# Routing stage three chunks deep, bias parts made ahead of attention, first gather moved up, four banks for the experts' first product

## The diff under test

In `finish`, three chunks are projected ahead and not two (three pairs of PSUM banks). VectorE's order becomes `projected(u)`, `normed(u-1)`, `parameters(u-2)`. The logits of a chunk go to the free end of a bank, and ScalarE copies them to SBUF before the next chunk. The bias parts are made in a small stage ahead of attention. The low part of the first expert's w1, and the gather of the first expert's rows, move from `experts` to the end of `finish`. In `experts`, the first product has four PSUM banks, and the buffer of hidden values lies in the memory of `fT`.

```diff
 def finish(k, ps, fT):
+        YB = 3
+        lg, kept = sb("logits", [P, NT, E]), k.sem("s8_logits_kept")
-            return k.tile_out(ps[:, 2 * (u % 2):2 * (u % 2) + 2], j)
+            return k.tile_out(ps[:, 2 * (u % YB):2 * (u % YB) + 2], j)
+        here = ps[:, 7, CW:CW + TC * E]
...
         @block.sync
-            sp.wait_ge(stored, 16 * (NCH + 2))
+            sp.wait_ge(meta_stored, 32)
+            sp.sem_inc(rows_written, 1)
+            sp.wait_ge(stored, 16 * NCH)
...
         @block.tensor
-            pe.wait_ge(init, 4)
+            pe.wait_ge(init, 1)
             def project(u):
-                if u >= 2:
-                    pe.wait_ge(y_ready, TC * (u - 1))
+                if u >= YB:
+                    pe.wait_ge(y_ready, TC * (u - YB + 1))
...
             def logits(u):
                 if u:
-                    pe.wait_ge(xT_ready, DM * u)
+                    pe.wait_ge(kept, u)
...
-            project(0)
-            project(1)
+            for u in range(YB):
+                project(u)
             for u in range(NCH):
-                if u + 2 < NCH:
-                    project(u + 2)
+                if u + YB < NCH:
+                    project(u + YB)
                 logits(u)
...
         @block.scalar
                 act.wait_ge(turned, u + 1)
-                if u:
-                    act.wait_ge(logits_ready, u)
                 for m in range(DM):
-                    nc.scalar.activation(xT[:, m, :], ps[:, 4 + m, 0:CW], ACT.Copy).then_inc(xT_ready, 1)
+                    nc.scalar.activation(xT[:, m, :], ps[:, 6 + m, 0:CW], ACT.Copy).then_inc(xT_ready, 1)
+                act.wait_ge(logits_ready, u + 1)
+                nc.scalar.activation(lg[:, TC * u:TC * u + TC, :], here.rearrange("p (t e) -> p t e", e=E),
+                                     ACT.Copy).then_inc(kept, 1)
...
         @block.gpsimd
-            inverse_root(rs, ve, var, rstd, 0)
-            inverse_root(rs, ve, var, rstd, 1)
-            for u in range(NCH):
-                inverse_root(hrs, hve, var2, rstd2, u)
-                if u + 2 < NCH:
-                    inverse_root(rs, ve, var, rstd, u + 2)
+            for u in range(NCH + 1):
+                if u < NCH:
+                    inverse_root(rs, ve, var, rstd, u)
+                if u >= 1:
+                    inverse_root(hrs, hve, var2, rstd2, u - 1)
+            pool.wait_ge(rows_written, 1)
+            pool.wait_ge(picked, 1)
+            for t in range(CT):
+                nc.gpsimd.indirect_dma_start(k.expert_rows[:, 0, t, :], None, k.rows_dram,
+                                             bass.IndirectOffsetOnAxis(ap=k.pick[:, t:t + 1], axis=0)).then_inc(k.rows_in[0], 16)
...
         @block.vector
-            (the bias parts: L1585 to L1596)
-            projected(0)
-            projected(1)
-            for u in range(NCH):
-                normed(u)
-                if u + 2 < NCH:
-                    projected(u + 2)
-                parameters(u)
+            for u in range(NCH + 2):
+                if u < NCH:
+                    projected(u)
+                if 1 <= u <= NCH:
+                    normed(u - 1)
+                if u >= 2:
+                    parameters(u - 2)
...
-            dve.wait_ge(logits_ready, NCH)
+            dve.wait_ge(kept, NCH)
...
+            dve.wait_ge(w1_high, 1)
+            nc.vector.tensor_tensor(k.w1_low[:], k.w1[:], k.w1_high[:].bitcast(F32), ALU.subtract)
             dve.wait_ge(table_out, 1)
...
 def experts(k, ps):
+        H_BANKS = (2, 3, 6, 7)
+        NB = len(H_BANKS)
...
-            eng.wait_ge(hid_ready, NH * e + r + 3)
+            eng.wait_ge(hid_ready, NH * e + r + 1 + NB)
...
-            nc.tensor.sem_inc(hid_ready, 2)
+            nc.tensor.sem_inc(hid_ready, NB)
...
-                        last = split_products(nc, ps[:, 2 + r % 2, 0:HC], (w1h[:, q, cols], w1l[:, q, cols]),
+                        last = split_products(nc, ps[:, H_BANKS[r % NB], 0:HC], (w1h[:, q, cols], w1l[:, q, cols]),
...
-                    nc.scalar.activation(hid[:, r % RING, :], ps[:, 2 + r % 2, 0:HC], ACT.Silu)
-                    nc.scalar.activation(hidh[:, f, cols], ps[:, 2 + r % 2, 0:HC], ACT.Silu).then_inc(hid_ready, 1)
+                    nc.scalar.activation(hid[:, r % RING, :], ps[:, H_BANKS[r % NB], 0:HC], ACT.Silu)
+                    nc.scalar.activation(hidh[:, f, cols], ps[:, H_BANKS[r % NB], 0:HC], ACT.Silu).then_inc(hid_ready, 1)
...
             def step(new, old):
                 if not old:
-                    nc.vector.tensor_tensor(w1l[:], w1[:], w1h[:].bitcast(F32), ALU.subtract).then_inc(w1_low, 1)
...
-            for e in range(2):
-                for t in range(CT):
-                    gather(k.pick[:, CT * e + t:CT * e + t + 1], e, t)
+            nc.gpsimd.sem_inc(w1_low, 1)
+            for t in range(CT):
+                gather(k.pick[:, CT + t:CT + t + 1], 1, t)
...
 def program(nc, dram, out):
-                    with nc.Block() as block:
+                with stage(k) as small:
+                    part, left = k.sb(small, "bo_part", [P, 3, D], BF16), k.sb(small, "bo_left", [P, 2, D])
...
+                        (the same steps as L1585 to L1596, beside the two instructions that stood here)
                 attention_inputs(k, ps, qT, kT)
                 attention(k, ps, qT, kT, fT)
```

More of the change, by code:

```diff
@@ L1422, in finish @@
         triub, onesb = sb("triu_bf16", [P, P], BF16), sb("ones_bf16", [P, P], BF16)
-        bo_left, bo_part = sb("bo_left", [P, 2, D]), sb("bo_part", [P, 3, D], BF16)
-        bo_rows = sb("bo_rows", [P, D], BF16)
         meta = sb("meta", [P, NT, META])
@@ L1440, in finish @@
         partition, tile_no, valid, trash_row = const(1), const(NT), const(1), const(BLOCKS)[0:CR]
-        names = ("consts", "init", "proj", "y", "bsteps", "steps", "hsteps", "var", "rstd", "var2", "rstd2", "params", "xs",
+        names = ("consts", "init", "proj", "y", "steps", "hsteps", "var", "rstd", "var2", "rstd2", "params", "xs",
                  "h_out", "turned", "xT", "logits", "dsteps", "diff", "exp", "both", "rank", "meta", "table",
-                 "table_out", "picked", "null", "w1_in", "w1_high")
-        (consts_in, init, proj, y_ready, bsteps, steps, hsteps, var, rstd, var2, rstd2, params, xs_ready, h_out, turned,
+                 "table_out", "picked", "null", "w1_in", "w1_high", "meta_stored",
+                 "rows_written")
+        (consts_in, init, proj, y_ready, steps, hsteps, var, rstd, var2, rstd2, params, xs_ready, h_out, turned,
          xT_ready, logits_ready, dsteps, diff_ready, exp_ready, both_ready, rank_ready, meta_ready, table_ready,
-         table_out, picked, null_ready, w1_in, w1_high) = (k.sem("s8_" + n) for n in names)
+         table_out, picked, null_ready, w1_in, w1_high, meta_stored,
+         rows_written) = (k.sem("s8_" + n) for n in names)
         x_stored = [k.sem(f"s8_x_stored{n}") for n in range(RS)]
@@ L1472, in _ @@
             sp.wait_ge(null_ready, 1)
-            sp.dma_start(k.rows_dram[NP:NP + 1, :], null[:]).then_inc(stored, 16)
+            sp.dma_start(k.rows_dram[NP:NP + 1, :], null[:]).then_inc(meta_stored, 16)
             x_rows = k.rows_dram[0:NP, :].rearrange("(t p) d -> p t d", p=P)
@@ L1482, in _ @@
             sp.wait_ge(meta_ready, 4)
-            sp.dma_start(x_rows[:, :, D:RW], meta[:]).then_inc(stored, 16)
+            sp.dma_start(x_rows[:, :, D:RW], meta[:]).then_inc(meta_stored, 16)
             for n in range(RS):
                 sp.wait_ge(x_stored[n], 16 * (NCH // RS))
-            sp.wait_ge(stored, 16 * (NCH + 2))
+            sp.wait_ge(meta_stored, 32)
+            sp.sem_inc(rows_written, 1)
+            sp.wait_ge(stored, 16 * NCH)
         @block.tensor
         def _(pe):
-            pe.wait_ge(init, 4)
+            pe.wait_ge(init, 1)
             def project(u):
-                if u >= 2:
-                    pe.wait_ge(y_ready, TC * (u - 1))
+                if u >= YB:
+                    pe.wait_ge(y_ready, TC * (u - YB + 1))
                 for j in range(TC):
@@ L1498, in project @@
                         nc.tensor.matmul(y_bank(u, j), fT[:, q, t * P:t * P + P], W["Wo"][:, q, :],
-                                         start=(q == 0 and j != 1), stop=False, skip_group_check=True)
-                    nc.tensor.matmul(y_bank(u, j), onesb[:], bo_rows[:], start=False, stop=True,
+                                         start=(q == 0), stop=False, skip_group_check=True)
+                    nc.tensor.matmul(y_bank(u, j), onesb[:], k.bo_rows[:], start=False, stop=True,
                                      skip_group_check=True).then_inc(proj, 1)
@@ L1508, in logits @@
                     for m in range(DM):
-                        last = nc.tensor.transpose(ps[:, 4 + m, j * P:j * P + P], xs[:, u % RS, j, m * P:m * P + P],
+                        last = nc.tensor.transpose(ps[:, 6 + m, j * P:j * P + P], xs[:, u % RS, j, m * P:m * P + P],
```

(79 more changed lines are left out.)

## What the kernel has to compute

```python
    # end of the second attention: f is the mean of two softmax-like averages
    y = f @ Wo.T + bo
    mu = y.mean(axis=-1, keepdims=True)
    var = jnp.mean((y - mu) ** 2, axis=-1, keepdims=True)
    out = x + ln_w * (y - mu) * jax.lax.rsqrt(var + LN_EPS) + ln_b
...
    # experts, on the layer norm of h
    logits = xf @ router_w.T
    probs = jax.nn.softmax(logits, axis=-1)
    k_probs, k_idx = jax.lax.top_k(probs, K)              # K = 2
    k_probs = k_probs / jnp.sum(k_probs, axis=-1, keepdims=True)
    ...                                                   # rank of a pair within its expert, capacity 705
    buf = jnp.zeros((E, capacity, H), x.dtype).at[flat_e, slot].add(dispatched)
    h = jax.nn.silu(jnp.einsum('ech,ehf->ecf', buf, w1))  # w1 (8, 256, 1024)
    out_buf = jnp.einsum('ecf,efh->ech', h, w2)           # w2 (8, 1024, 256)
    ...
    return combined.reshape(B, T, H) + x
```

## Where the time went without the edit

| | |
|---|---|
| median of 3 runs | 1223.43 us (1223.15 to 1224.14) |
| profiled execution | 1225.85 us, its span 1224.1 us |
| busy in the span: TensorE, VectorE, ScalarE, GpSimd | 1003.5, 720.9, 572.8, 500.7 us |
| `finish`, TensorE: first projection to end of last logits | 803.41 to 880.96 us |
| `finish`, granted TensorE clock 870 to 886 us | 0.50 |
| turning and logits of the last two chunks, start | 870.69, 875.75 us |
| `finish`, update of `H` (L1554), one activation | 590 ns |
| table of source rows written (L1717) | 901.38 us |
| first six gathers issued | 903.40 to 912.26 us |
| first turning of gathered rows (L1808) | 916.63 us |
| first expert matmul | 921.83 us |
| copy of a 128x2048 tile on ScalarE (L1562) | 1.91 us |

### One profiled run, no edit

One profiled execution on the slowest core, in us unless ns is written; L12 is line 12 of the kernel. 1 busy time (PEld: TensorE's weight loads), 2 busy tenths in 40 slices (PEclk: granted clock), 3 DMA queues, 4 the chain that ended last, 5 costly groups with the idle time before them and its releaser, 6 DMA issues. The chain is left out here.

```text
span 1224.1 us, 17924 instructions
## 1 busy us (share of the span) xinstructions
PE 1003.5 (82%) x5433; PEld 787.1 (64%) x5434; DVE 720.9 (59%) x1565; ACT 572.8 (47%) x888; POOL 500.7 (41%) x408
## 2 busy tenths in 40 slices
PE   6959976994477695899999999856618999999996
PEld 2537754663244364677777777645518999999986
DVE  1565874553799442677777777553446655566441
ACT  1427982212577332566666666412405444445540
POOL 7020005441000243556556556211036877777563
PEclk9969997997699698899999999876558999999998
DMA  9400000000000014543443543011232543344322
GB/s 327 143 0 1 0 0 1 0 1 0 1 0 0 1 52 83 64 71 50 73 69 47 77 66 50 1 65 51 78 106 72 117 106 61 88 109 109 89 25 25
DMA packets 49693, 69.79 MB, mean 57 GB/s; under 512 B 10235, under 2 KB 41877, under 8 KB 47221
## 3 DMA queue, kind: packets, MB, share of 16 engines
q1 hardware_dynamic: 39542, 55.03, 19.7%
q0 software_dynamic: 10112, 14.27, 6.9%
HBM read 56.26 MB, written 13.01 MB: 57 GB/s over the span
## 5 line engine op out<-in xcount | busy, mean ns | idle before, releaser
L1248 PE MATMUL ps<-s_exp_and_cauchy,s_value_blocks 128*128 128x282 f32 x576 | 161.8, 418 | 3.3 <-issue 3.3
L1216 POOL TENSOR_TENSOR s_value_blocks<-s_values,s_head_sum 128x1024 f32<-128x1024 f32 x32 | 75.6, 2363 | 132.5 <-PE ps L1280 127.4
L1861 ACT ACTIVATE s_hidden<-ps 128x360 f32<-128x360 f32 x128 | 60.5, 473 | 146.1 <-PE ps L1727 144.2
L1248 PEld LDWEIGHTS ps<-s_exp_and_cauchy,s_value_blocks 128*128 128x128 f32 x576 | 104.3, 193 | 26.6 <-issue 3.9
L1966 POOL DMA_INDIRECT out_dram<-s_out,s_out_row x48 | 85.2, 1775 | 65.3 <-DVE s_out L1926 56.9
L1727 PE MATMUL ps<-s_w_high,s_hidden_low 128*120 128x256 f32 x384 | 107.7, 280 | 0.0
L1727 PE MATMUL ps<-s_w_low,s_hidden_high 128*120 128x256 f32 x384 | 107.5, 280 | 0.0
L1727 PE MATMUL ps<-s_w_high,s_hidden_high 128*120 128x256 f32 x384 | 107.3, 279 | 0.0
L1727 PE MATMUL ps<-s_xT_high,expert_w_high 128*128 128x360 f32 x256 | 90.5, 354 | 11.4 <-ACT s_hidden_high L1862 10.1
L1771 DVE TENSOR_TENSOR s_hidden_low<-s_hidden,s_hidden_high 128x360 fp32r<-128x360 f32 x64 | 66.6, 1041 | 48.4 <-ACT s_hidden_high L1862 48.4
L1771 POOL TENSOR_TENSOR s_hidden_low<-s_hidden,s_hidden_high 128x360 fp32r<-128x360 f32 x64 | 82.3, 1287 | 22.2 <-ACT s_hidden_high L1862 21.3
(11 more groups left out here) (301 smaller groups left out, 2393.6 us busy)
## 6 DMA issues: line engine op xcount, KB each, us to landing
s_values<-values SPq DMA_DIRECT2D x128, 128.0 KB, 3.9
expert_w<-in_w_dram SPq DMA_DIRECT2D x8, 1024.0 KB, 5.4
s_w<-in_w_dram SPq DMA_DIRECT2D x8, 1024.0 KB, 5.2
patches<-in_patches_dram SPq DMA_DIRECT2D x2, 1536.0 KB, 14.5
values<-s_v SPq DMA_DIRECT2D x6, 384.0 KB, 2.5
token_rows<-s_x SPq DMA_DIRECT2D x6, 384.0 KB, 2.7
out_dram<-H SPq DMA_DIRECT2D x6, 384.0 KB
s_values<-values SPq DMA_DIRECT2D x128, 16.0 KB, 3.9
```

The costliest lines, as they stand in the source:

```text
L1216: nc.gpsimd.tensor_tensor(vb[:, n, 0:NKC - 1, :], v8[:, slot, 0:NKC - 1, cols], same_head, ALU.mult).then_inc(vb_ready, 1)
L1248: nc.tensor.matmul(o_pw, vb[:, n, j, :], pw[:, n, j, :], start=(j == 0), stop=(j == NKC - 1), skip_group_check=True)
L1861: nc.scalar.activation(hid[:, r % RING, :], ps[:, 2 + r % 2, 0:HC], ACT.Silu)
```

## Timing with the edit

The kernel now needs 1.7% less time.

| | before | after |
|---|---|---|
| median | 1223.79 us | 1203.24 us |
| ratio, with 95% interval | | 0.9832 (0.982 to 0.9844) |
| span of the profiled execution | 1224.1 us | 1201.3 us |
| last small stage ahead of attention to first projection of `finish` | 390.89 us | 391.80 us |
| `finish`: first projection to end of last logits ("the loop") | 77.55 us | 62.41 us |

What follows compares the result with a forecast made beforehand. The prediction took the routing stage, its border to the experts, and the experts as all on the path to the end. Terms -5 + 1 + 0.6 - 1.6 - 10 = -15 us gave 1208.4 us, range 1201 to 1217.

Steps and rivals of the forecast that it cites:

- The banks: Experts: two more banks hold 2 us of products, removing nearly all of TensorE's 10.1 us wait for hidden values: -10 us.
- the term of -5 us for the loop: Routing loop: parameters no longer wait for a late projection; 72.5 us estimated against 77.5, more gain if the clock rises.
- The price of the copy of the logits: Routing loop: ScalarE copies logits before normalizing the next chunk, so a chunk without projections lasts about 7.7 us against 5.1.
- The bias parts: Ahead of attention: about 2.4 us of work moves there and clearing semaphores costs about 1 us: +1 us.
- The border: Routing stage to experts: early gathers gain only 1.6 us; the logits copy and w1's low part cost 0.6.
- the time for which the barrier is held: Border: six early gathers at 1.3 us each hold the routing stage's barrier for about 8 us.
- The strongest other way: Loop, border, experts: serial ScalarE chain and held barrier cost 8 us, ScalarE still limits experts; 1231 us; slower given 0.04.

## Review

### Why the time came out inside the range, and which step missed

**The main cause.** The kernel became 20.6 us faster (1223.79 to 1203.24 us), by two things. The loop of the routing stage fell from 77.55 to 62.41 us; put alone into the kernel before, it made that kernel 1210.5 us, 13.9 us less. The experts became 9.4 us shorter by the four banks for their first product; alone these made the kernel 1214.3 us, 10.0 us less. The two make 23.9 us, so what else the change does adds up to a loss of about 3 us. That the time fell inside the range of 1201 to 1217 us owes something to luck: the forecast had 5 us for the loop, where 15.1 came, and the range was wide enough for that; the border, forecast to gain, took 1.7 us back.

**The banks: the wait right, the size in part by luck.** The prediction took the 10.1 us that TensorE waited for ScalarE's hidden values, and gave the change nearly all of it. With the banks alone that wait was gone, and the stage took 291.9 us and not 302.3. Two things that the prediction did not have nearly cancel. One is a new wait of 6.1 us in the changed kernel, about 0.9 us in each of seven experts: the turning of the next expert's rows waits until VectorE has split the rows turned before into their high and low parts. The other is that TensorE's busy time fell too (280.9 to 275.6 us for the same 2004 instructions). Most of that is small waits that the record counts as busy. Without a break, matmuls of the first product start 0.16 to 0.17 us apart; the second of these three of the kernel before starts 0.26 us after the one ahead of it:

```profile
961.11 0.33 PE L1727 MATMUL ps<-s_xT_high,s_w_low 128*128 128x360 f32 x1
961.37 0.43 PE L1727 MATMUL ps<-s_xT_high,expert_w_high 128*128 128x360 f32 x1
961.64 0.33 PE L1727 MATMUL ps<-s_xT_low,expert_w_high 128*128 128x360 f32 x1
```

Counted in the trace without the stage's first 6 us, where the clock was still low, 88 starts of the kernel before were 0.08 to 0.18 us late in this way, 8.7 us in all; in the changed kernel 29 were, 2.3 us in all, and with the banks alone 28. So having but two banks had cost TensorE about 16 us and not 10, and the new wait took most of the difference back.

**The loop: the mechanism right, the size a third.** The prediction said that VectorE's parameters of a chunk stood behind the evaluation of a projection that TensorE starts only after the preceding logits, and that the change ends this taking of turns. With nothing but the one line for the parameters moved ahead of that evaluation, two chunks ahead as before, the loop took 62.9 us and the kernel 1210.0 us. So that order, and not a third chunk in flight, is the cause. The step that failed is the term of -5 us for the loop: it priced the chunks at the durations of the slow clock, and named a higher clock only as an extra, without a size. TensorE's idle time fell by about 5 us (24.7 to 19.7). But its busy time fell by another 10.1 us, as two whole chunks were now turned and multiplied at the full clock, and only 4 of the 18 tiles were projected wholly or partly at the slow level, where it had been 11. Four lines of the changed kernel's timeline show both levels, for the turning of a chunk and its logits:

```profile
840.42 0.84 PE L1515 MATMUL ps<-ident_sb,s_x 128*128 128x128 f32 x6 [0.79 <-ACT s_x L1555]
842.70 1.50 PE L1521 MATMUL ps<-router_sb,s_xT 128*128 128x8 f32 x12 [1.43 <-ACT s_xT L1563]
...
860.68 1.51 PE L1515 MATMUL ps<-ident_sb,s_x 128*128 128x128 f32 x6 [1.85 <-ACT s_x L1555]
863.15 2.73 PE L1521 MATMUL ps<-router_sb,s_xT 128*128 128x8 f32 x12 [0.96 <-ACT s_xT L1563]
```

The first pair, at 2.4 GHz (granted clock 1.00 from 833.20 to 844.20 us), stands in a stretch of projections and logits with no wait over 1.5 us; the second, at 1.2 GHz (0.50 from 846.57 to 865.88 us), stands among the last three chunks, which have no projections, and waits of 1.9 to 2.4 us for each chunk. In the kernel before, TensorE waited 6.65 us for the first normalized chunk and 4.1 us for each of the next three, all of them were turned at the slow level, and a tile projected there took 1.2 to 2.1 us for its four records, against 1.03. The second chunk of the kernel before:

```profile
837.10 1.51 PE L1509 MATMUL ps<-ident_sb,s_x 128*128 128x128 f32 x6 [4.11 <-ACT s_x L1550]
839.58 2.73 PE L1516 MATMUL ps<-router_sb,s_xT 128*128 128x8 f32 x12 [0.96 <-ACT s_xT L1560]
```

How much of the 15.1 us is the clock's was measured by filling these waits of the kernel before with matmuls that nobody reads: with the order untouched the clock of the loop rose from 0.63 to 0.82, the loop fell by 7.9 us, and the kernel from 1224.2 to 1217.4 us. The kernel's own 198 instructions were then busy about 43 us, as in the changed kernel (42.7) and not 52.8, so about 2 of the 10 us that the clock gave went into waits. So with the old order this clock is worth about half of the loop's gain; the other 7 us came only with the order. The page "TensorE: Matmul & The Clock Gate" of the Trainium skill says in "What's actually happening" that "the default state is throttled, and activity releases the throttle"; by that rule idle time is paid twice here, and the filled waits, 7.9 us, bear it out.

**The price of the copy of the logits: about right.** For the last chunks, which have no projection, the prediction had 7.7 us each against 5.1 before, as ScalarE copies the logits before it normalizes the next chunk. They took 7.06 us (from one turning to the next, 853.62 to 860.68 us).

**The bias parts: right up to the loop.** The prediction gave them +1 us on balance. From the small stage ahead of attention to the first projection the kernel took 390.89 us before and 391.80 after. But the loop of the changed kernel was 1.1 us shorter than with the new loop alone (62.4 against 63.5 us), so the move may have paid for itself; this was not tried by itself.

**The border: the sign missed.** The prediction saw that six early gathers hold the stage's barrier and that VectorE would wait for the small table of expert numbers, and still gave the early gather a gain of 1.6 us, less 0.6 for the logits' copy and for w1's low part. The border became 1.7 us longer. The gathers started 0.9 us earlier after the table, where 1.5 had been forecast. The term that failed is the time for which the barrier is held: the six gathers took 7.5 us, to 895.17 us, near the 8 us of the forecast, but the loads behind the barrier started 4.0 us later still, where they start 0.9 us after VectorE's last instruction in the kernel before. So the loads began 12.3 us after the table was written, and VectorE stood idle to 904.13 us. With the gather put back the border took 38.7 us and not 42.5, and the kernel 1198.8 us; with the early gather left and the small table loaded in the routing stage it took 39.2 us, and the kernel 1198.8 us as well. So the early gather is a loss of 3.9 us, and 3.4 of them are the wait for this table. The change's other move at the border, the low part of w1 ahead of the table, appears to be a gain: without the early gather the border is 2.2 us shorter than before (38.7 against 40.9), while the new loop alone left it at 41.1; the move was not tried by itself. What holds the barrier for 4.0 us after the last gather's instruction was not tried, and stays open. It was 4.0 us again with the small table loaded early. The twelve gathers from this table landed at a median of 4.1 us after their issue, so the barrier may have waited for the last rows.

**The strongest other way did not come:** it had been 1231 us, with ScalarE, not the banks, limiting the experts and its serial chain in the loop eating the gain. ScalarE does not limit the experts, and the chain costs the last three chunks, which have no projections, 2 us each.

### What to carry to other kernels

In an in-order queue, look at what stands ahead of a short instruction that another engine waits for: one line's place on VectorE was worth as much here as the new loop with its third pair of banks. When a change takes waits from TensorE in a stage with a granted clock below 1, price its instructions at both levels, and give the range both sums. Where TensorE waits for a buffer, look at the starts of its matmuls and not only at its idle time, as short waits can hide in busy time: 8.7 us did here before the change. Before work moves ahead of a barrier, list every load that starts behind it, the smallest ones too: one of 4 KB cost 3.4 us.

### What the runs showed of the hardware

In the kernel before the granted clock stayed at 0.50 from 870.69 to 880.96 us, while TensorE turned the last two chunks and multiplied them with the router, with a wait of 0.96 us in each. In the changed kernel the same work on the second and third chunk, with projections between, ran at 1.00 (833.20 to 844.20 us).

One gather of the kernel before took twice as long as its neighbours, while VectorE subtracted two tiles of 128x2048 in SBUF (907.83 to 910.12 us, L1905), and the gather behind it came 1.3 us late. GpSimd's timeline there:

```profile
907.37 0.98 POOL L1939 DMA_INDIRECT s_rows<-token_rows,slot_source  x1 [0.30 <-issue]
908.66 2.31 POOL L1939 DMA_INDIRECT s_rows<-token_rows,slot_source  x1 [0.30 <-issue]
911.28 0.98 POOL L1939 DMA_INDIRECT s_rows<-token_rows,slot_source  x1 [0.31 <-issue]
```

With that subtraction moved ahead of the gathers, the first twelve all took 0.98 to 1.06 us. The same stands in the experts of the kernel before, where GpSimd scatters the results:

```profile
946.81 1.66 POOL L1966 DMA_INDIRECT out_dram<-s_out,s_out_row  x1 [3.06 <-DVE s_out L1926]
948.60 2.28 DVE L1930 TENSOR_TENSOR s_w_low<-expert_w,expert_w_high 128x2048 fp32r<-128x2048 f32 x1
949.56 2.80 POOL L1966 DMA_INDIRECT out_dram<-s_out,s_out_row  x1 [1.09 <-DVE s_out L1926]
952.67 1.60 POOL L1966 DMA_INDIRECT out_dram<-s_out,s_out_row  x1 [0.30 <-issue]
```

All seven scatters that ran into such a subtraction took 2.78 to 2.80 us, the other 41 took 1.58 to 1.66. Gathers that overlapped one for only their last 0.4 to 0.5 us were not longer (0.98 and 1.01 us). The page "GPSIMD Engine Reference" of the Trainium skill says in "1. Specifications" that GpSimd shares its SBUF interfaces with VectorE, with contention when a VectorE instruction has two inputs in SBUF; the gather of 2.31 us and these seven scatters agree with it.
